# Rows checked by totals of their sums, the flag raised and loaded earlier, and tile 4 projected in three terms

## What was changed

Each row sum also yields a total over its columns (`zsum`), and the check of the rows asks whether 0 times that total is 0, where before it compared the variances with a bound. This check moves from behind the last variance to behind the reciprocals of the last four tiles. ScalarE raises the flag one normalisation earlier, and SyncE loads it ahead of its last store. Tile 4 joins tiles 0 to 3 in the projection in three terms, in the buffers of tile 0.

```diff
+TERMS = IT + 1
         def in_terms(f, r):
-            return f is fast and r < IT
+            return f is fast and r < TERMS
         def transposed(act, f, r):
             act.wait_ge(f.zt_mm, r + 1)
             if in_terms(f, r):
-                nc.scalar.activation(ZT_hi[:, r, :], bank(r)[:, 0:D], ACT.Copy).then_inc(f.zt_set, 1)
+                if r >= IT:
+                    act.wait_ge(f.y_mm, r - IT + 1)
+                nc.scalar.activation(ZT_hi[:, r % IT, :], bank(r)[:, 0:D], ACT.Copy).then_inc(f.zt_set, 1)
                 return
         def transposed_low(dve, r):
             dve.wait_ge(fast.zt_set, r + 1)
-            nc.vector.tensor_tensor(ZT_lo[:, r, :], bank(r)[:, 0:D], ZT_hi[:, r, :].bitcast(F32), ALU.subtract)\
+            if r >= IT:
+                dve.wait_ge(fast.y_mm, r - IT + 1)
+            nc.vector.tensor_tensor(ZT_lo[:, r % IT, :], bank(r)[:, 0:D], ZT_hi[:, r % IT, :].bitcast(F32), ALU.subtract)\
               .then_inc(zt_lo_set, 1)
...
             store(sp, fast, RT - 2, RT - 1, stored)
-            store(sp, fast, RT - 1, RT, stored)
             sp.wait_ge(flag_set, 1)
             again = sp.value_load(flag[0:1, 0:1], min_val=0, max_val=1)
+            store(sp, fast, RT - 1, RT, stored)
...
             normalise_act(act, fast, IT)
+            raise_flag()
             normalise_act(act, fast, IT + 1)
-            raise_flag()
             act.wait_ge(flag_set, 1)
...
             def rows_held():
-                dve.wait_ge(fast.mv_set, RT)
-                nc.vector.tensor_scalar(within[:, G_ROWS:GUARDS], mv[:, :, 1], VAR_MAX, None, ALU.is_le).then_inc(checked, 1)
+                dve.wait_ge(fast.zf_set, RT)
+                nc.vector.tensor_scalar(within[:, G_ROWS:GUARDS], zsum[:, :], 0.0, 0.0, ALU.mult, ALU.is_equal).then_inc(checked, 1)
                 dve.wait_ge(checked, 5)
                 nc.vector.tensor_reduce(held[:, :], within[:, :], AX.X, ALU.min).then_inc(held_set, 1)
             def sums(r):
...
-                nc.vector.tensor_tensor(Zf[:, r % IT, 0:E1], prior[:, :], bank(r)[:, 0:E1], ALU.add).then_inc(fast.zf_set, 1)
+                nc.vector.tensor_tensor_reduce(out=Zf[:, r % IT, 0:E1], in0=prior[:, :], in1=bank(r)[:, 0:E1], scale=1.0,
+                                               scalar=0.0, op0=ALU.add, op1=ALU.add,
+                                               accum_out=zsum[:, r:r + 1]).then_inc(fast.zf_set, 1)
...
-            for r in range(IT, RT):
+            for r in range(IT, RT - 1):
                 sums(r)
+            for r in range(IT, TERMS):
+                transposed_low(dve, r)
+            sums(RT - 1)
             reciprocals(dve, fast, 1)
+            rows_held()
             for r in range(IT, RT - 2):
                 end_of(dve, fast, r)
             end_of(dve, fast, RT - 2)
             end_of(dve, fast, RT - 1)
-            rows_held()
             normalise_dve(dve, fast, RT - 2)
             normalise_dve(dve, fast, RT - 1)
```

More of the change, by code:

```diff
@@ L81 @@
 TINY = 2.0 ** -60
-RANGE_MAX, SCORE_MAX, W_MAX, VAR_MAX = 8.0, 1024.0, 2.0, 1.0e30
+RANGE_MAX, SCORE_MAX, W_MAX = 8.0, 1024.0, 2.0
 G_MAX, G_MIN, G_SRC, G_W, G_CONST, G_RANGE, G_ROWS = range(7)
 GUARDS = G_ROWS + RT
+TERMS = IT + 1
 def segment_of(b):
@@ L155, in build @@
         flag = sb("flag", [P, 1], I32)
+        zsum = sb("zsum", [P, RT])
         rden = sb("rden", [P, RT])
@@ L292, in project @@
                     for k in range(KD):
-                        last = nc.tensor.matmul(y_bank(r), z[:, r, k * P:(k + 1) * P], w[:, k, :],
+                        last = nc.tensor.matmul(y_bank(r), z[:, r % IT, k * P:(k + 1) * P], w[:, k, :],
                                                 start=(n == 0 and k == 0), stop=(n == 2 and k == KD - 1))
```

## The computation

```python
H = X @ W_fc + b_fc                                   # X: 8192 x 256
scores = (H @ w_att[:256])[:, None] + (H @ w_att[256:])[None, :] + b_att
scores = where(A > 0, scores, -1e9)                   # A: 8192 x 8192, 0 or 1
alpha = softmax(scores, axis=1)
x = layernorm(X + alpha @ H)                          # eps 1e-5
```

## Baseline

| what | value |
|---|---|
| time, median of 3 runs | 154.78 us (154.75 to 155.33) |
| the profiled execution's own time | 155.79 us |
| its span, slowest core (core 6) | 154.0 us |
| spans of the 8 cores | 152.2 to 154.0 us |
| PE busy | 136.6 us (89%) |
| DVE busy | 115.9 us (75%) |
| ACT busy | 116.0 us (75%) |
| chain that ended last | DMA 67%, PE 12%, ACT 7%, DVE 6% |

### Its profile

How to read it: one execution, slowest core, us unless ns; L and a number is a source line. 1 busy time by engine, 2 the same in 40 slices (tenths; PEclk the granted TensorE clock), 3 DMA queues, 4 the chain that set the end, 5 groups by cost and what they waited for, 6 DMA issues and landing times.

```text
span 154.0 us, 3328 instructions; the slowest of 8 cores (152.2 to 154.0 us)
## 1 busy us (share of the span) xinstructions
PE 136.6 (89%) x1191; PEld 116.8 (76%) x1191; DVE 115.9 (75%) x400; ACT 116.0 (75%) x186; POOL 27.3 (18%) x53
## 2 busy tenths in 40 slices
PE   7968839957999878999999999999999999999950
PEld 7857628746888667888888788888886877899830
DVE  1379496697639399889897989895967759758791
ACT  3244669587999784989979689999886899864540
POOL 4300300500070000071000050025000700005260
PEclk9999999999999999999999999999999999999995
DMA  5999999999999999999999999999999997000024
GB/s 158 234 313 304 343 346 321 335 330 349 332 330 326 333 361 330 347 332 318 344 341 334 342 326 318 352 330 334 320 345 333 326 343 252 34 0 0 26 121 139
DMA packets 9235, 43.50 MB, mean 283 GB/s; under 512 B 1024, under 2 KB 1280, under 8 KB 6528
## 3 DMA queue, kind: packets, MB, share of 16 engines
q1 hardware_dynamic: 9216, 43.26, 84.5%
HBM read 42.21 MB, written 1.05 MB: 281 GB/s over the span
## 4 chain that ended last, share of the span: by engine, by line
DMA 67%; PE 12%; ACT 7%; DVE 6%; issue 3%; POOL 1%; SPq 1%; ACTq 0%; POOLq 0%
DMA raw<-in_adjT 67%; PE banks L876 7%; ACT mask L508 6%; DVE G L638 2%; PE banks L293 2%; PE banks L299 2%; ACT G L488 2%; PE banks L266 1%; DVE mask L725 1%; POOL e L454 1%; DVE xsum L665 1%; DVE y L309 1%; DVE stats L314 1%; POOL rstd L327 0%; SPq L400 0%
## 5 line engine op out<-in xcount | busy, mean ns | idle before, releaser
L876 PE MATMUL banks<-G,mask 128*128 128x257 f16 x1024 | 117.8, 273 | 9.5 <-ACT mask L508 5.6
L876 PEld LDWEIGHTS banks<-G,mask 128*128 128x128 f16 x1024 | 98.2, 97 | 26.4 <-issue 9.6
L508 ACT ACTIVATE mask<-raw,step_bias 128x1024 f16<-128x1024 int32 (+1 forms) x71 | 70.2, 1033 | 15.7 <-DMA raw<-in_adjT 15.4
L454 POOL TENSOR_TENSOR e<-euler,above 128x4 f32<-128x4 f32 (+1 forms) x15 | 18.2, 1225 | 99.0 <-DVE above L623 99.0
L638 DVE SCALAR_TENSOR_TENSOR G<-x_all,e,G 128x256 f16<-128x256 f32 x64 | 26.9, 481 | 8.3 <-ACT G L488 8.3
L488 ACT ACTIVATE G<-x_all,e 128x256 f16<-128x256 f32 x64 | 27.2, 496 | 3.2 <-POOL e L454 2.6
L596 DVE CUSTOM_DVE_ANT_0 junk_dve<-x_all,wd 128x256 bf16<-128x256 f32 x60 | 21.6, 420 | 0.6 <-DMA x_all<-in_x_nodes 0.4
L646 DVE TENSOR_SCALAR banks<-banks,e 128x257 f32<-128x257 f32 x28 | 11.7, 486 | 8.7 <-PE banks L876 4.9
L665 DVE TENSOR_TENSOR xsum<-xsum,x_all 128x1024 f32<-128x1024 f32 x14 | 17.1, 1220 | 0.0
L498 ACT ACTIVATE banks<-banks,e 128x257 f32<-128x257 f32 x28 | 10.6, 435 | 0.1
L327 POOL TENSOR_TENSOR rstd<-mv,mhalf 128x1 f32<-128x1 f32 x8 | 4.5, 566 | 21.3 <-DVE mv L318 21.2
(11 more groups left out here) (85 smaller groups left out, 73.1 us busy)
## 6 DMA issues: line engine op xcount, KB each, us to landing
raw<-in_adjT SPq DMA_DIRECT2D x21, 1024.0 KB, 17.4
raw<-in_adjT SPq DMA_DIRECT2D x22, 512.0 KB, 16.5
x_all<-in_x_nodes SPq DMA_DIRECT2D x16, 512.0 KB, 17.0
out<-y SPq DMA_DIRECT2D x1, 512.0 KB, 3.6
consts<-in_W_att SPq DMA_DIRECT2D x1, 259.5 KB, 2.6
out<-y SPq DMA_DIRECT2D x1, 256.0 KB, 3.3
out<-y SPq DMA_DIRECT2D x2, 128.0 KB, 2.6
```

What stands on the lines that cost most here:

```text
L454: nc.gpsimd.tensor_tensor(e[:, cols], euler[:, 0:JT + with_factor], above[:, cols], ALU.pow).then_inc(e_set, 1)
L508: nc.scalar.activation(mask[:, n % MSK, at], raw[:, n % RAW, at], ACT.Sigmoid, bias=step_bias[:, 0:1], scale=200.0).then_inc(mask_set, 1)
L876: return nc.tensor.matmul(bank(h * IT + i)[:, 0:E1], mask[:, n % MSK, at:at + P], g_slot(b)[:, t, part, 0:E1], start=(b == 0 and t == 0 an ...
```

## On the chip

New time over old: 1.0079, so slower.

| | before | after |
|---|---|---|
| time, median of 18 runs each | 155.68 us | 156.52 us |
| ratio, with its 95% interval | | 1.0079 (1.0053 to 1.0106) |
| profiled execution: own time | 155.79 us | 155.97 us |
| its span, slowest core | 154.0 us (core 6) | 154.1 us (core 0) |
| spans of the 8 cores | 152.2 to 154.0 us | 153.1 to 154.1 us |

The change makes the kernel slower by 0.8%, about 1.2 us. The 155.68 us of before come from the 18 runs that stood beside the changed kernel's; the 154.78 us of the table further up come from three of them. In a few executions of a kernel the cores of one die took longer; the ratios and the means over executions leave these out.

A forecast was written before the change was run, and what follows sets the result against it. From 144 us TensorE and VectorE trading tiles 4 to 7, then the closing chain to the last store, set the time. A last store 1.2 us later, less 0.1 to 0.2, made 154.78 + 1.0 = 155.8 us, range 154.9 to 156.5.

The forecast's parts named there:

- About 155.8 us, 154.9 to 156.5.: Whole kernel: forecast time and range, from 154.78 + 1.0 us; slower by over 0.5% was given 0.64.
- The check costs nothing at the end, so moving it gains nothing there.: Kernel's end: the 0.4 us row check on VectorE runs while GpSimd's power is awaited, so removing it frees nothing.
- VectorE's added work uses up its slack and delays the residual of tile 4 by 0.35 us.: Ahead of tile 4's residual: 1.1 us added on VectorE against 0.24 and 0.52 us idle; 0.35 us reach the last normalisation.
- Six short products save 0.2 to 0.4 us of TensorE's time.: Projection of tile 4: six short products take 0.2 to 0.4 us off TensorE's 1.11 us.
- near 145.3 as before: Projection of tile 4 on TensorE: starts later, after the low part, yet ends at about the same time, 145.3 us.
- The load holds the last store until 152.1, 1.2 us later.: SyncE's queue at the end: flag load lasts until about 152.1, last store 1.2 us after 150.91, the 0.35 us included.
- 0.1 to 0.2 us back, as the last two stores no longer overlap.: Landing of the last store: 0.1 to 0.2 us regained because the last two stores no longer overlap.

## Looking back

### Why the prediction was right in its direction and wrong in its steps

**The outcome and its main cause.** The change makes the kernel slower by 0.8% (ratio 1.0079, 1.0053 to 1.0106), about 1.2 us. The larger part comes from raising the flag early. It lets ScalarE and TensorE reach the end of the block 1.9 us sooner, their instruction fetches then run beside the last stores, and the last store lands more slowly. With the load behind the last store again and tile 4 in full f32, so that of the change only the totals, the early check and the early flag were left, the last store was issued 0.07 us sooner than before but landed after 3.18 us instead of 2.41, and the mean span of the cores (first to last instruction, over all executions) was 0.64 us (0.48 to 0.80) above before. With ScalarE and TensorE also made to wait, ahead of their branch, until the stores had landed, the landing was back at 2.38 us and the mean span 0.39 us above before, of which 0.3 us is what that wait adds behind the landing. That it is the fetches that slow the landing is inferred, as said below. The smaller part is tile 4 in three terms: with it the mean span is 0.31 us longer (0.10 to 0.52), and the residual of tile 4 starts 0.30 us later. The place of the flag's load adds nothing that can be told from noise.

In the changed kernel itself, in the one execution of each that was profiled, the last store is issued 0.57 us later, counted from the first store's issue (6.60 us instead of 6.03), and it lands 0.36 us more slowly (2.77 us after its issue instead of 2.41, mean of the cores). Together these are 0.93 us, a ratio of 1.006, which the interval holds, and the mean span of the cores over all executions is 0.92 us longer (0.76 to 1.08). The 0.3 us from there to the 1.2 us of the slowest core are not explained. Against the mean spans the same sum gives 0.94 us for 0.95 measured with the load put back, 0.65 for 0.61 with tile 4 in f32, 0.70 for 0.64 with both, and 2.10 for 1.89 with the flag loaded twice, just outside that one's interval (1.70 to 2.08). With ScalarE's and TensorE's branches held until the stores have landed, which adds 0.3 us behind the landing, it gives 0.61 for 0.74 in the whole change, and 0.21 for 0.39 (0.22 to 0.56) in the kernel with both undone.

**"About 155.8 us, 154.9 to 156.5."** The direction was right. The step forecast, 1.0 us on 154.78 us, is a ratio of 1.0066, and this is inside the measured interval. The 156.52 us measured lie just outside the range; beside them the kernel before took 155.68 us and not 154.78. That the sum was nearly met is partly luck: the issue of the last store came 0.57 us later where 1.2 us were forecast, and the landing, which was to give 0.1 to 0.2 us back, cost 0.36 us. The steps that failed are the size of the first and the sign of the second.

**"The check costs nothing at the end, so moving it gains nothing there."** Right for the check itself: with it early, the load behind the last store and tile 4 in f32, the way from the first store's issue to the end of the last one's took 5.96 us instead of 6.03, a gain of 0.07 us. GpSimd's last power is shorter by that much, 0.61 us where it was 0.69 while the check ran on VectorE; why isn't shown. But the early check also lets the flag be raised earlier, and that was not free, as said above.

**"VectorE's added work uses up its slack and delays the residual of tile 4 by 0.35 us."** The delay was there, 0.30 us: the residual starts 0.35 us behind the first store's issue instead of 0.05. But it is not VectorE's. Its added work was also smaller than summed: three sums with their totals took 1.27 us where three plain ones took 1.23. VectorE waited 0.26 us for TensorE before that residual, and with tile 4 in full f32, the check and the accumulator's reads still in place, the residual was back at 0.05 us and the issues of the four stores took 6.29 us instead of 6.60. The cost is the way of tile 4 through one more engine. The chain of waits of the changed kernel, core 0 (start us, us, what):

```profile
142.73 0.23 PE banks L268 x2
...
142.99 0.39 ACT ZT_hi L276
...
143.41 0.43 DVE ZT_lo L287
...
143.88 0.98 PE banks L299 x6
```

And that of the kernel before, which projects tile 4 in f32 (core 6):

```profile
143.40 0.22 PE banks L266 x2
143.62 0.45 PE banks L876 x4
144.07 0.22 PE banks L266 x2
144.28 0.94 PE banks L299 x4
```

Before, TensorE filled the time of ScalarE's copy with the last products and the transposes of tile 5, and the projection began 0.88 us after the transposes of tile 4 did. Now it begins 1.15 us after them, as the low part must be there too.

**"Six short products save 0.2 to 0.4 us of TensorE's time."** Wrong. The group of six took 0.98 us on the chain, the four f32 products 0.94 us (1.11 us by the timeline's row that the forecast went by, so 0.13 us less even so). In tiles 2 and 3, whose twelve products run back to back, a tile takes 0.71 us (1.42 us for x12); a group that starts from an idle engine doesn't reach that. This is the step that hid the cause of tile 4's delay: the forecast had TensorE end "near 145.3 as before" and put the delay on VectorE.

**"The load holds the last store until 152.1, 1.2 us later."** The load does hold the queue, but the size was wrong: 0.57 us, with 0.2 us of it from the later last normalisation. The forecast read the load from the time between the last store's issue and SyncE's drain, which gave 1.35 us for load and branch together. Only the load's 0.86 us stand ahead of the store, and half a microsecond of branch stays behind it. The rows of the load's line were in the trace of before and would have said so: 463 ns and 183 ns, with short gaps. It began when the store of tile 6 had been issued, so of its 0.86 us all but 0.34 us passed under the last normalisation and the power that it waits for. With the load put back behind the last store the issues took 6.26 us. The Trainium skill, page "Runtime: NRT & Kernel Launch", section "The ~15µs preamble/postamble breakdown", gives about 1.3 us for a `TENSOR_LOAD` of several registers from HBM. Here one word from SBUF took 0.28 to 0.49 us on SyncE, which is another memory and a smaller load and so no test of that figure.

**"0.1 to 0.2 us back, as the last two stores no longer overlap."** Wrong in sign, and this is the step whose failure teaches most. The landing became 0.36 us slower. Raising the flag early sends ScalarE and TensorE to the end of the block 1.9 us earlier, counted from the first store's issue, and 0.6 to 1.6 us behind an engine's arrival there a fetch of 8 or 16 KB of instructions begins, whose packet takes up to 2 us. Before, on three cores all of these fetches came after the last landing, which took 2.0 to 2.2 us, and on the other five the first began 0.1 to 1.4 us ahead of it (2.0 to 3.2 us); now they run beside the stores on all eight. Holding the two engines' branches until the stores have landed, and nothing else, brought the landing from 2.77 to 2.15 us and the ratio from 1.0079 to 1.0042; in the kernel with load and projection undone, the landing from 3.18 to 2.38 us. The five kernels with the flag raised early and no such wait landed after 2.77 to 3.36 us, the kernel before and the two with the wait after 2.15 to 2.41 us. The waits hold back all that an engine does from its branch on; that it is the fetches, the only traffic beside the stores that the trace shows there, is inferred, and how a fetch slows a store is open. The same page of the Trainium skill, section "Instruction fetch mechanics", says that each sequencer drives its own DMA queue to fetch instructions in blocks of 16 KiB and that a taken branch breaks the sequential prefetch. The trace agrees in part: the packets are of 8 and 16 KB, and they stand on two queue numbers for all five engines. The page also says that a taken branch stalls until its target is there, if that lies outside the instructions already fetched. Whether it did here isn't shown; the engines' drains came before these fetches.

**The two costs trade.** Putting the load back took 0.34 us off the issues and added 0.34 us to the landing, and the mean span of the cores stayed the same: 153.55 us with the load ahead of the last store, 153.59 us behind it, and in full f32, timed in the same rounds, 153.25 and 153.28 us (each difference with an interval of 0.2 us to either side). So the load's place alone cost nothing that shows, though a second load did: 154.53 us, 1.0 us more. Why the landing takes the gain back is open. That a later store escapes the fetches doesn't explain it, for with two loads ahead of it the last store goes later still and lands after 3.36 us. That landings differ from one execution to the next is also seen: each kernel's landing is from eight cores of one execution, 1.98 to 3.22 us in the kernel before. The shift with the branches held was found in two pairs of kernels, and the mean spans over all executions bear it out: they fell by 0.26 us (0.10 to 0.42) in the changed kernel and 0.34 us (0.17 to 0.52) in the other, 0.25 us when each is taken against its own rounds, with the 0.3 us that the wait adds already in them.

### What to carry to other kernels

At the end of a kernel, follow the last store to its landing and look at everything that shares the DMA engines until then, instruction fetches too: an engine that is let go earlier is not free of cost if its instruction fetches then fall beside the last store. A value loaded into a register on the queue that issues stores is in series with the next store: here 0.34 of the load's 0.86 us moved the last store, and the rest passed under a wait. Yet with the load behind the store the landing was slower by as much, so an earlier issue isn't yet an earlier end. A multi-step split of a product pays where its pieces run back to back behind other tiles, not for the one tile whose next engine is already waiting: there the extra hop through another engine cost 0.27 us, and the short products saved none of it.

### What the runs showed of the hardware that was not expected

- A load of one word of SBUF into a register of SyncE took 465 ns and, straight after another, 284 ns; with its register operations 0.86 us and 0.58 us of the queue. On the other engines it took 0.47 to 0.81 us.
- The packet of an instruction fetch of 8 or 16 KB took 0.3 to 2.1 us, one of a store 0.05 us. A last store of 128 KB landed after 1.9 us at best without them, and after 2.5 to 3.2 us beside them in the changed kernel; but 2.6 and 3.0 us were also seen where hardly a fetch was near.
- A sum that also gives its total is two instructions, 0.42 and 0.08 us, but they overlap: three such sums took 1.27 us, three plain ones 1.23 us.
- The wait of an engine for the stores' landing, placed behind the load of its flag and ahead of its branch, made the end 0.3 us later on ScalarE and TensorE: from the last landing to the end 0.80 us instead of 0.49.
